# Order of the first transfers, the wait for the bias rows, and the place of the out projection in an eight-core transformer layer

## What was changed

Query/key weights stay in their order behind the first tokens, but the ones after the third are issued behind the constants. The value bias and the value weights come next, then the second tile's tokens, the output bias, and the output weights in two halves with a semaphore each. The first residual rows wait for the second value half. VectorE waits for the value bias at its first value eviction, not ahead of its first eviction. In a slot, the out projection moves behind the fourth filler group (`fill(G, 3)`), the transposes of the normed rows behind the fifth; residual, square and root move with them.

```diff
 # TensorE, in a slot
                 fill(G, 2)
-                out_projection(G)
                 if more:
                     k_transposes(G + 1)
                 fill(G, 3)
+                out_projection(G)
+                fill(G, 4)
                 if G > 0:
                     x1_transposes(G - 1)
-                fill(G, 4)
                 fill(G, 5)
 # out_projection
-                if G == 0:
-                    e.wait_ge(sem["wo"], 16)
                 for n2 in range(2):
+                    if G == 0:
+                        e.wait_ge(sem["wo%d" % n2], 16)
 # VectorE
-            e.wait_ge(sem["bias"], 32)
             e.wait_ge(sem["const"], 7)
             for idx in range(24):
+                if idx == 16:
+                    e.wait_ge(sem["vb"], 16)
...
                 fill(G, 2)
+                fill(G, 3)
                 residual(G)
-                fill(G, 3)
+                fill(G, 4)
                 moments(G)
                 if G > 0:
                     x1_evacuation(G - 1)
                 reciprocal(G)
-                fill(G, 4)
                 fill(G, 5)
 # ScalarE
                     k_tokens(G + 1)
+                fill(G, 4)
                 square(G)
                 root(G)
-                fill(G, 4)
 # GpSimd
             load_x_fm(0)
-            for i in range(4):
-                ... wqk 4+i, wqk i
-            ... vb_bc, ob_bc (both on "bias"), wv 0, wv 1
+            load_wqk(4)
+            load_wqk(0)
+            load_wqk(5)
             ... constants
-            e.dma_start(out=wo[:], in_=wo_h, max_dma_last_dim=8192).then_inc(sem["wo"], 16)
+            for i in (1, 6, 2, 7, 3):
+                load_wqk(i)
+            ... vb_bc (on "vb"), wv 0, wv 1
             load_x_fm(1)
-            e.wait_ge(sem["bias"], 32)
+            ... ob_bc (on "ob"), wo half 0, wo half 1
+            e.wait_ge(sem["ob"], 16)
             add_bias(0)
 # SyncE
             e.dma_start(out=cols[:], in_=cols_h).then_inc(sem["cols"], 16)
+            e.wait_ge(sem["wv1"], 16)
             load_xr(0)
             load_xr(1)
```

More of the change, by code:

```diff
@@ L32 @@
 SEMAPHORES = (
-    "const", "cols", "bias", "wo", "xf0", "xf1", "xr0", "xr1", "tm0", "tm1", "fm0", "fm1",
+    "const", "cols", "vb", "ob", "wo0", "wo1", "xf0", "xf1", "xr0", "xr1", "tm0", "tm1", "fm0", "fm1",
     "wqk0", "wqk1", "wqk2", "wqk3", "wqk4", "wqk5", "wqk6", "wqk7", "wv0", "wv1",
@@ L78, in build_core_program @@
     vb_h = nc.dram_tensor("vb", [1, D], F32, kind="ExternalInput").ap()
-    wo_h = nc.dram_tensor("wo", [P, DC * D], F32, kind="ExternalInput").ap()
+    wo_h = nc.dram_tensor("wo", [2, P, DC * 512], F32, kind="ExternalInput").ap()
     ob_h = nc.dram_tensor("ob", [1, D], F32, kind="ExternalInput").ap()
@@ L108, in build_core_program @@
     pairs[1], _ = at("wgu1", [P, 2, DC, 512], BF16)
-    wo, base = at("wo_bf", [P, DC, D], BF16)
+    wo, base = at("wo_bf", [P, 2, DC, 512], BF16)
     pairs.append(put("wgu5", [P, 2, DC, 512], BF16, base))
@@ L288, in out_projection @@
                 e.wait_ge(sem["yev"], G + 1)
-                if G == 0:
-                    e.wait_ge(sem["wo"], 16)
                 for n2 in range(2):
+                    if G == 0:
+                        e.wait_ge(sem["wo%d" % n2], 16)
                     for kc in range(DC):
-                        ins = e.matmul(ps[:, YO + n2, :], y_fm[:, kc, :], wo[:, kc, n2 * 512:(n2 + 1) * 512],
+                        ins = e.matmul(ps[:, YO + n2, :], y_fm[:, kc, :], wo[:, n2, kc, :],
                                        start=(kc == 0), stop=(kc == DC - 1))
@@ L591, in normalise, with load_wqk @@
                                 ALU.add, ALU.mult).then_inc(sem["ln"], 1)
-            load_x_fm(0)
-            for i in range(4):
-                e.dma_start(out=wqk[:, 4 + i, :, :], in_=wqk_h[4 + i],
-                            max_dma_last_dim=8192).then_inc(sem["wqk%d" % (4 + i)], 16)
+            def load_wqk(i):
                 e.dma_start(out=wqk[:, i, :, :], in_=wqk_h[i],
                             max_dma_last_dim=8192).then_inc(sem["wqk%d" % i], 16)
[L599 to L603, removed]
+            load_x_fm(0)
+            load_wqk(4)
+            load_wqk(0)
+            load_wqk(5)
             e.memset(ident[:], 0.0).then_inc(sem["const"], 1)
@@ L614, in _ @@
             e.memset(eps[:], EPS).then_inc(sem["const"], 1)
-            e.dma_start(out=wo[:], in_=wo_h, max_dma_last_dim=8192).then_inc(sem["wo"], 16)
-            load_x_fm(1)
-            e.wait_ge(sem["bias"], 32)
+            for i in (1, 6, 2, 7, 3):
+                load_wqk(i)
+            e.dma_start(out=vb_bc[:], in_=vb_h.partition_broadcast(P)).then_inc(sem["vb"], 16)
+            for n2 in range(2):
+                e.dma_start(out=wv[:, n2, :, :], in_=wv_h[n2],
+                            max_dma_last_dim=8192).then_inc(sem["wv%d" % n2], 16)
+            load_x_fm(1)
+            e.dma_start(out=ob_bc[:], in_=ob_h.partition_broadcast(P)).then_inc(sem["ob"], 16)
+            for n2 in range(2):
+                e.dma_start(out=wo[:, n2, :, :], in_=wo_h[n2],
+                            max_dma_last_dim=8192).then_inc(sem["wo%d" % n2], 16)
+            e.wait_ge(sem["ob"], 16)
             add_bias(0)
@@ L742 @@
     vb = np.ascontiguousarray(bias[2 * D:].reshape(1, D))
-    wo = np.ascontiguousarray(np.asarray(L0_attn_out_w, np.float32).reshape(D, DC, P)
-                              .transpose(2, 1, 0)).reshape(P, DC * D)
+    wo = np.ascontiguousarray(np.asarray(L0_attn_out_w, np.float32).reshape(2, 512, DC, P)
+                              .transpose(0, 3, 2, 1)).reshape(2, P, DC * 512)
     ob = np.ascontiguousarray(np.asarray(L0_attn_out_b, np.float32).reshape(1, D))
```

## The computation

```python
qkv = x @ Wqkv_w.T + Wqkv_b                  # x: 16 x 2048 x 1024, 16 heads of 64
k = k * scale
scores = einsum('bhld,bhmd->bhlm', q, k)
y = einsum('bhlm,bhmd->bhld', scores * causal, v)
x = layernorm(x + y @ out_w.T + out_b)
h = silu(x @ (w_gate / 127).T) * (x @ (w_up / 127).T)     # hidden size 3072
x = layernorm(x + h @ (w_down / 127).T)
```

## The kernel as it stood

| | |
|---|---|
| Time, three runs | 1602.08, 1686.95, 1909.3 us |
| Profiled execution: its own time, span of the slowest core | 1601.03 us, 1599.5 us |
| TensorE busy | 1547.2 us (97%) |
| VectorE, ScalarE, GpSimd busy | 428.9, 381.2, 175.3 us |
| First matmul | at 18.98 us |
| First value projection | at 70.64 us |
| First slot (end of tile 0's projections) | at 85.77 us |

### Profiler output for the unedited kernel

One profiled execution on the slowest core, in us unless ns is written; L12 is line 12 of the kernel. 1 busy time (PEld: TensorE's weight loads), 2 busy tenths in 40 slices (PEclk: granted clock), 3 DMA queues, 4 the chain that ended last, 5 costly groups with the idle time before them and its releaser, 6 DMA issues.

```text
span 1599.5 us, 23462 instructions; the slowest of 8 cores (1597.0 to 1599.5 us)
## 1 busy us (share of the span) xinstructions
PE 1547.2 (97%) x9154; PEld 726.4 (45%) x9154; DVE 428.9 (27%) x801; ACT 381.2 (24%) x581; POOL 175.3 (11%) x158
## 2 busy tenths in 40 slices
PE   1899999999999999999999999999999999999997
PEld 0345545544545444444444444444444444444443
DVE  0244344443444443212112212212112112211211
ACT  0132333233233244112112113112112112112111
POOL 2112222222122111000000000000000000001001
PEclk8899999999999999999999999999999999999999
DMA  9857876765321271711011012002002002002001
GB/s 162 140 98 161 142 136 150 132 141 119 81 67 67 80 250 41 243 60 46 1 47 60 1 40 66 1 36 70 0 21 86 0 17 90 1 7 73 0 1 53
DMA packets 38875, 119.49 MB, mean 75 GB/s; under 512 B 3824, under 2 KB 3824, under 8 KB 37744
## 3 DMA queue, kind: packets, MB, share of 16 engines
q0 software_dynamic: 9776, 36.18, 15.3%
q1 hardware_dynamic: 28992, 81.81, 15.2%
HBM read 120.59 MB, written 48.23 MB: 106 GB/s over the span
## 4 chain that ended last, share of the span: by engine, by line
PE 95%; DMA 2%; ACT 1%; issue 0%; POOL 0%; DVE 0%; POOLq 0%; DVEq 0%; ACTq 0%
PE ps L334 21%; PE ps L207 20%; PE ps L221 20%; PE ps L174 14%; PE ps L185 7%; PE ps L293 7%; DMA ob_bc<-ob 2%; PE ps L243 1%; PE ps L257 1%; PE ps L264 1%; PE ps L304 1%; PE ps L313 1%; PE ps L282 1%; ACT L511 0%; ACT L529 0%
## 5 line engine op out<-in xcount | busy, mean ns | idle before, releaser
L207 PE MATMUL ps<-x_fm,wgu 128*128 128x512 bf16 x1536 | 362.9, 379 | 4.0 <-ACT silu_s L511 4.0
L221 PE MATMUL ps<-x_fm,wgu 128*128 128x512 bf16 x1536 | 362.9, 379 | 0.0
L334 PE MATMUL ps<-wd_bf,h_fm 128*128 128x512 bf16 x1536 | 332.8, 379 | 0.0
L174 PE MATMUL ps<-x_fm,wqk_bf 128*128 128x512 bf16 x1024 | 240.9, 383 | 39.7 <-DVE qk L383 20.2
L396 DVE TENSOR_TENSOR h_fm<-silu_s,ps 128x512 bf16<-128x512 bf16 x192 | 132.1, 688 | 506.4 <-PE ps L221 465.8
L207 PEld LDWEIGHTS ps<-x_fm,wgu 128*128 128x128 bf16 x1536 | 149.5, 98 | 183.8 <-issue 5.2
L334 PEld LDWEIGHTS ps<-wd_bf,h_fm 128*128 128x128 bf16 x1536 | 150.3, 98 | 181.2
L221 PEld LDWEIGHTS ps<-x_fm,wgu 128*128 128x128 bf16 x1536 | 149.9, 98 | 179.8
L511 ACT ACTIVATE silu_s<-ps 128x512 bf16<-128x512 f32 x192 | 114.8, 598 | 467.1 <-PE ps L207 466.9
L174 PEld LDWEIGHTS ps<-x_fm,wqk_bf 128*128 128x128 bf16 x1024 | 94.1, 98 | 145.2 <-issue 44.5
L524 ACT ACTIVATE sqs<-h1f 128x1024 bf16<-128x1024 f32 x64 | 67.7, 1058 | 301.2 <-DVE h1f L432 296.6
(11 more groups left out here) (53 smaller groups left out, 557.4 us busy)
## 6 DMA issues: line engine op xcount, KB each, us to landing
xr<-x SPq DMA_DIRECT2D x32, 512.0 KB, 4.3
out<-h1f SPq DMA_DIRECT2D x32, 512.0 KB, 2.6
x_fm<-xT POOLq DMA_DIRECT2D x8, 1024.0 KB, 11.4
x1t_scr<-x_tm SPq DMA_DIRECT2D x32, 256.0 KB, 2.3
x1f_scr<-x1f SPq DMA_DIRECT2D x32, 256.0 KB, 3.6
wgu_scr<-wgu POOLq DMA_DIRECT2D x16, 512.0 KB, 9.7
x_fm<-x1f_scr SPq DMA_DIRECT2D x8, 1024.0 KB, 6.9
wgu<-wgu_scr SPq DMA_DIRECT2D x4, 2048.0 KB, 14.7
```

What stands on the lines that cost most here:

```text
L174: ins = e.matmul(ps[:, b, :], wqk[:, oc // 2, kc, (oc % 2) * P:(oc % 2 + 1) * P], x_fm[:, T % 2, kc, :], start=(kc == 0), stop=(kc == DC - 1))
L207: ins = e.matmul(ps[:, b, :], pairs[hc // 4][:, 0, kc, (hc % 4) * P:(hc % 4 + 1) * P], x1_fm[:, f % 2, :, kc, :], start=(kc == 0), stop=(k ...
L221: ins = e.matmul(ps[:, b, :], pairs[hc // 4][:, 1, kc, (hc % 4) * P:(hc % 4 + 1) * P], x1_fm[:, f % 2, :, kc, :], start=(kc == 0), stop=(k ...
L334: ins = e.matmul(ps[:, b + n2, :], h_fm[:, hc, cc * P:(cc + 1) * P], wd[:, hc, n2 * 512:(n2 + 1) * 512], start=(hc == 0), stop=(hc == H3C ...
```

## Expected

TensorE, busy 97% of the span, was taken as the bound, so only idle time could be won: 20.2 + 4 - 4 - 1 + 4 = 23 us off 1601 us, so 1578 us, range 1568 to 1592 us.

## Timing with the edit

Run time went down by 1.2%.

The changed kernel takes 1582.59 us (median) against 1602.08 us: a ratio of 0.9879, 95% interval 0.9866 to 0.9892, so 1.2% less. By the 2% rule it is "within 2%", as forecast (1578, range 1568 to 1592). Ratios, here and in the experiments, compare only executions in which no die ran at a lower clock.

The account below looks back on a forecast made before the run.

Parts of the forecast that it names:

- The pause of 20.2 us for the eviction goes: Query/key stage: TensorE's 20.2 us wait for VectorE's first eviction, held until both bias rows land, was to vanish.
- The first weights come 4 us sooner: Kernel start: with the two 512 KB residual transfers held back, the first query/key weights were to land 4 us sooner.
- the estimate from the landing time of 6.7 us: Kernel start: from the residual transfers' 6.7 us landing time, sharing the engines, it put the first weights 4 us sooner.
- A new wait of about 4 us for the second half of the value weights: Value projections: TensorE arrives at about 46 us, the second weight half at about 51 us, costing about 4 us.
- 1 us for the output weights at the first out projection: First out projection: the output weights, now loaded last, may cost another 1 us.
- 4.0 us of SiLU waits vanish: Last tile's slots: the later out projection lets the SiLU eviction precede the square, so 4.0 us of waits should go.
- The way to the other side that the prediction feared: All 32 slots: residual, square, moments, evictions end 1 us late each, giving about 1610 us; chance 0.05 slower by over 2%.

## Looking back

### Why the prediction was right, and which terms were off

The main cause: before the change VectorE waited, ahead of its first eviction, for both bias rows, and the output bias, the last of them, was queued behind all query/key weights and landed at 45.5 us. TensorE stood still for 20.2 us. The change takes that wait away, and its order of the transfers keeps TensorE from standing still as long at the transfers that come next. With the wait alone taken away the kernel took 1596.5 us (0.44% less than before), with all but that it took 1595.96 us (0.48% less), and with both 1582.59 us (1.21% less). The two parts alone would add up to 0.92%; with intervals of about 0.17% on each, that surplus is only just clear of the noise, but the profiles show where it comes from: with the wait alone taken away, TensorE waited 7.0 us for the value weights and 3.1 us for the second tile's tokens and ran slowly behind these pauses.

The prediction added up 20.2 + 4 - 4 - 1 + 4, which is 23.2 and which it called 23 us; the two spans differ by 18.5 us. The mechanism was right, and the terms were off by up to 4 us. Term by term:

- The pause of 20.2 us for the eviction goes: right. It goes entirely, with another 0.5 us for a key eviction. The 128 query/key matmuls run in 30.75 us without a gap; before, they took 30.98 us beside the pauses. The pause also had a slow restart, which the prediction did not count: the granted clock was 0.51 from 46.5 to 49.5 us, about 1.4 us lost. That went too, but the changed kernel's first matmuls ran slowly for about as much longer (the first 21 took 7.65 us, about 3.0 us over their time at full speed; before, the first 16 took 5.15 us, about 1.5 us over), so only 0.2 us was won by it.
- The first weights come 4 us sooner because the residual rows no longer share the DMA engines: too much. The first matmul moved from 18.98 to 16.59 us, so 2.4 us (by the medians of the eight cores from 18.4 to 15.6 us). With the residual rows loaded early again and all else of the change kept, it came at 18.97 us, and the kernel took 1584.49 us, some 2 us more. The step that failed is the estimate from the landing time of 6.7 us: it took more than half of the time in which the residual rows share the engines as lost to the tokens. But while they were under way the engines moved more in all, 176 GB/s from 2.5 to 19 us before against 134 GB/s from 2.5 to 16.5 us after.
- A new wait of about 4 us for the second half of the value weights: right, 3.8 us measured. The half was put at 51 us and came at 54.0 us, and TensorE reached the stage at 47.3 instead of 46 us; the first weights' gain, smaller by 1.6 us, explains the second delay and about half of the first, and the rest is open. Not foreseen was a wait of 1.2 us for the first half.
- Not in the sum: the restart behind that wait. The clock that was granted fell to 0.50 in the pause, and 16 matmuls took 6.40 us where the next 16 took 3.63 us. That is 2.8 us, nearly as much as the wait. With the second half's transfer left out, the wait and the slow matmuls both went: the first slot came 7.4 us sooner (about 3.8 + 2.8, and 0.7 from first weights that landed sooner), and the kernel took 1577.06 us, 5.5 us less than the changed one; the rest of its span was 1.8 us longer, and why stays open.
- 1 us for the output weights at the first out projection: it did not come. The two halves land at 74.1 and 80.0 us, and the out projection begins at 79.95 us with the first and needs the second 1.7 us later.
- 4.0 us of SiLU waits vanish: nearly. They became one wait of 1.0 us at the end of the slots. With the out projection alone moved, the kernel took 1599.8 us, about 3.0 us less than the kernel before beside it.

So 20.7 + 0.2 + 2.4 - 1.2 - 3.8 - 2.8 + 3.0 = 18.5 us, the whole difference of the spans to within the rounding of the terms. The forecast was 4.7 us too high: the first weights gained 1.6 us less, the pauses before the values cost 3.8 us more with the restart, the SiLU waits gave 1.0 us less, while the output weights, the key eviction and the query/key stage gave 1.7 us back.

The way to the other side that the prediction feared, evictions that end too late in each slot, did not come about: with the out projection alone moved TensorE has no new wait in the 28 slots that run beside projections. The square stands behind the SiLU or key eviction now, as counted, and there was slack for that. What the prediction did not weigh is how much hangs on the place of the second tile's tokens: its sum has nothing for them and gives no reason for that. It came true because the change loads them ahead of the output weights. With these tokens behind the output weights again the kernel took 1594.1 us: a wait of 10.5 us at the first slot, and 11.5 of the 19.5 us were gone.

The Trainium skill says on its page "DMA: Bandwidth & Descriptors", section "Issuing engines are not separate DMA queues", that transfers run on the same 16 engines and interleave, whichever engine issued them. The traces agree: the residual rows, issued by SyncE, put off GpSimd's first weights by 2.4 us.

### What to carry to other kernels

An eviction that waits for more than it reads holds up everything that needs its bank: let each instruction wait for its own operands, at the latest place. When such a wait goes, look up the landing times of all the transfers that come next and put them in the order of their use, or the time is spent at the next of them; here each half of the change alone gave 0.4 to 0.5%, both gave 1.2%. A pause of TensorE that comes or goes is to be booked with the slow restart behind it (1.4 to 4.3 us here), not by its length alone.

### What the runs showed of the hardware

- A pause can cost more than its length, and in these runs what it added did not grow with the length. In the changed kernel, pauses of 3.8 to 5.8 us for the second half of the value weights were followed, on its eight cores, by 1.4 to 2.8 us lost on the next 16 matmuls. The pause of 20.2 us in the kernel before was followed by about 1.4 us lost, one of 10.5 us, in the changed kernel with the second tile's tokens behind the output weights, by 2.3 us. In the kernel with only the bias wait taken away, a pause of 3.1 us at the first slot was followed by a stretch of about 9 us with groups at half speed, 4.3 us lost, while on two other cores of it pauses of 1.4 and 2.3 us there were followed by a group at full speed (8 matmuls in 1.89 us). The stretches of the slowest core there (length; busy us and count of PE, PEld, VectorE, ScalarE and GpSimd; granted clock, DMA share, GB/s):

```profile
75.00:78.20 3.20, 0.06 (x4) 0.02 (x1) 1.66 (x2) 0.00 (x0) 0.74 (x1) 0.82 0.33 65
78.20:82.00 3.80, 3.79 (x14) 1.29 (x16) 0.00 (x0) 0.13 (x1) 0.00 (x0) 0.50 1.00 133
82.00:85.00 3.00, 3.00 (x36) 1.56 (x31) 0.00 (x0) 2.19 (x3) 0.00 (x0) 0.50 0.92 164
```

  Even TensorE's own work there (PE busy 3.79 of 3.80 us) did not bring the clock back at once. The Trainium skill, page "TensorE: Matmul & The Clock Gate", section "What's actually happening", tells the same two levels, 1.2 and 2.4 GHz, with the lower as the default state that activity releases; the granted 0.50 and 1.00 here agree.
- The landing of a broadcast bias row varies much from core to core. In the kernel before, and in two kernels with its order of transfers but one other part of the change, both rows together (512 KB as written) landed 2.4 to 6.1 us behind the last query/key weights, with a median of about 4.1 us, while 512 KB of query/key weights took about 3.1 us. The slowest core of the kernel before is the one in which they took longest, 5.2 us: there the output bias landed at 45.5 us, with the engines busy throughout and only 102 GB/s moved from 40 to 45 us, and TensorE's pause was 20.2 us; on the other seven cores it landed at 42.7 to 44.4 us, and the pause was 17.9 to 18.9 us.
